# One semaphore count in the attention loop: which exponential the value product waits for

**Trace summary.** The page is one execution under the profiler, slowest core; times in us unless marked ns, Lnnn a source line. Parts: engine busy times, 40 slices in busy tenths (PEclk is TensorE's granted clock), DMA queues, the critical chain, the costliest instruction groups (busy, mean ns, idle before and its releaser), DMA issues.

```text
span 4275.2 us, 30420 instructions; the slowest of 8 cores (4257.9 to 4275.2 us)
## 1 busy us (share of the span) xinstructions
PE 2637.4 (62%) x12032; PEld 965.2 (23%) x12032; DVE 770.1 (18%) x1587; ACT 1027.8 (24%) x609; POOL 51.5 (1%) x64
## 2 busy tenths in 40 slices
PE   7777555555555555555555555555169995179994
PEld 3332111111111111111111111111134442134442
DVE  2221000000000000000000000000643335643335
ACT  0002333333333333333433333433000000000000
POOL 0000000000000000000000000000000000000000
PEclk9887555555555555555555555555579997589997
DMA  6551000000000000000000000000324452234442
GB/s 83 77 79 30 0 0 0 0 0 0 1 0 0 0 0 0 0 0 0 0 0 1 0 0 0 0 0 0 59 37 74 77 79 55 59 63 73 74 74 58
DMA packets 63111, 113.24 MB, mean 26 GB/s; under 512 B 2496, under 2 KB 23008, under 8 KB 62976
## 3 DMA queue, kind: packets, MB, share of 16 engines
q0 software_dynamic: 58368, 94.53, 14.6%
q1 hardware_dynamic: 4608, 16.78, 1.1%
HBM read 197.32 MB, written 8.39 MB: 48 GB/s over the span
## 4 chain that ended last, share of the span: by engine, by line
PE 62%; ACT 24%; DVE 7%; issue 4%; DMA 2%; DVEq 0%; ACTq 0%; POOL 0%; SPq 0%; POOLq 0%
ACT s_RC L339 24%; PE s_PS L605 21%; PE s_PS L300 12%; PE s_PS L282 11%; PE s_PS L312 10%; PE s_PS L218 4%; PE s_PS L239 3%; DMA s_RC<-xfm 1%; DVE s_RC L434 1%; PE s_PS L363 1%; DMA s_RC<-xqf 1%; DVE s_RC L642 0%; DVE s_QO L492 0%; DVE s_RC L646 0%; DVE s_RC L441 0%
## 5 line engine op out<-in xcount | busy, mean ns | idle before, releaser
L339 ACT ACTIVATE s_RC<-s_PS,s_cb 128x2048 bf16<-128x2048 f32 x512 | 1007.1, 1967 | 1620.4 <-PE s_PS L282 1620.4
L300 PE MATMUL s_PS<-s_RC,s_RB 128*64 128x512 bf16 x2048 | 519.8, 596 | 1130.3 <-ACT s_RC L339 1130.3
L605 PE MATMUL s_PS<-s_RB,s_QO 128*128 128x512 bf16 x4096 | 887.7, 380 | 9.9 <-DVE s_gates L560 9.9
L282 PE MATMUL s_PS<-s_QO,s_RA 64*128 64x512 bf16 x2048 | 511.4, 595 | 37.9 <-ACT s_RC L339 36.8
L312 PE MATMUL s_PS<-s_RC,s_ozb 128*64 128x512 bf16 x2048 | 531.9, 601 | 0.0
L605 PEld LDWEIGHTS s_PS<-s_RB,s_QO 128*128 128x128 bf16 x4096 | 401.4, 98 | 495.3 <-issue 14.6
L353 DVE CAST s_QO<-s_PS 128x1024 bf16<-128x1024 f32 x16 | 19.6, 1224 | 2555.2 <-PE s_PS L312 2555.2
L300 PEld LDWEIGHTS s_PS<-s_RC,s_RB 128*64 128x64 bf16 x2048 | 111.7, 137 | 1553.8 <-issue 1553.7
L312 PEld LDWEIGHTS s_PS<-s_RC,s_ozb 128*64 128x64 bf16 x2048 | 209.2, 167 | 201.4 <-issue 192.1
L666 ACT ACTIVATE s_tE<-s_tB 128x1 f32<-128x1 f32 x16 | 3.2, 203 | 991.6 <-DVE s_tB L658 991.6
L623 DVE SCALAR_TENSOR_TENSOR s_RB<-s_PS,s_gates,s_RA 128x1024 f32<-128x1024 f32 x128 | 164.3, 1283 | 278.4 <-PE s_PS L605 278.4
(11 more groups left out here) (74 smaller groups left out, 519.1 us busy)
## 6 DMA issues: line engine op xcount, KB each, us to landing
s_RB<-ew POOLq DMA_DIRECT2D x32, 2048.0 KB, 16.7
s_RC<-xfm POOLq DMA_DIRECT2D x16, 1024.0 KB, 11.0
s_RC<-xtm SPq DMA_DIRECT2D x16, 512.0 KB, 3.6
y<-s_RC SPq DMA_DIRECT2D x16, 512.0 KB, 2.6
s_RC<-xqf POOLq DMA_DIRECT2D x4, 1024.0 KB, 16.1
s_RC<-wkT POOLq DMA_DIRECT2D x1, 2048.0 KB, 18.0
s_RC<-wvT POOLq DMA_DIRECT2D x1, 2048.0 KB, 17.7
s_RC<-wqT POOLq DMA_DIRECT2D x1, 2048.0 KB, 17.6
```

The costliest lines, as they stand in the source:

```text
L282: ins = t.matmul(PS[:, head * 1024 + qc * 512: head * 1024 + (qc + 1) * 512], RA[rows, c * SQ + kc * 128: c * SQ + (kc + 1) * 128], QO[row ...
L300: t.matmul(PS[orow, 2048 + qc * 512: 2048 + (qc + 1) * 512], RB[:, kcp * D + hh * 64: kcp * D + (hh + 1) * 64], P[:, head * 1024 + qc * 51 ...
L339: sc.activation(pbuf(kc % 2), PS[:, 0:2048], AF.Exp, bias=cb3[:, :], scale=0.125).then_inc(sE, 1)
L605: ins = t.matmul(PS[:, pb + jh * 512: pb + (jh + 1) * 512], QO[:, dc * TOK + t_i * 128: dc * TOK + (t_i + 1) * 128], wbuf(par)[:, dc * 102 ...
```

**Old kernel.**

- Time, median of 3 runs: 4341.43 us (4278.3 to 4514.51)
- Profiled execution, its own time: 4276.76 us
- Its span on the slowest core: 4275.2 us (8 cores: 4257.9 to 4275.2)
- PE busy: 2637.4 us (62%)
- ACT busy: 1027.8 us (24%)
- DVE busy: 770.1 us (18%)
- Mean granted TensorE clock, cores: 0.668 to 0.675 of full speed
- Line 339 (ACT): busy, idle before it: 1007.1 us, 1620.4 us
- Line 300 (PE): busy, idle before it: 519.8 us, 1130.3 us
- Line 312 (PE): busy, idle before it: 531.9 us, 0.0 us
- Line 282 (PE): busy, idle before it: 511.4 us, 37.9 us

**Computes.**

```python
q = (x @ Wq.T).reshape(N, S, H, hd).transpose(0, 2, 1, 3)
k = (x @ Wk.T).reshape(N, S, H, hd).transpose(0, 2, 1, 3)
v = (x @ Wv.T).reshape(N, S, H, hd).transpose(0, 2, 1, 3)
energy = jnp.einsum('nhqd,nhkd->nhqk', q, k)
attn = jax.nn.softmax(energy / jnp.sqrt(jnp.float32(hd)), axis=3)
out = jnp.einsum('nhql,nhld->nhqd', attn, v)
...
x = _layernorm(x + attention(x), axis=-1)
x = _layernorm(x + moe(x), axis=-1)
```

**Change tried.** The products with P of step kc-1 wait for `exp_need` exponentials instead of `exp_need + 1`, that is for the one of step kc-1 and no longer for the one of step kc. Nothing else differs.

```diff
                     def ftPV(t, c=c, kcp=kcp, exp_need=exp_need, ve_need=ve_need):
-                        t.wait_ge(sE, exp_need + 1)
+                        t.wait_ge(sE, exp_need)
                         if ve_need > 0:
                             t.wait_ge(vE, ve_need)
                         emit_pvz(t, c, kcp, kcp == 0, False).then_inc(tV, 1)
```

**Forecast.** Attention was bounded by the chain of exponential, scores and hand-overs: sixteen pairs of 31 steps plus ends, with 1648 us of rest, made 3396 us at half clock, 3188 us at full; swinging between them, 3270 us, range 3170 to 3420 us.

**Effect.** The edit saved 24.9% of the run time.

The kernel after takes 3222.22 us, median of 9 runs, against 4330.27 us of 10 runs of the kernel before. The ratio is 0.7513, with a 95% interval of 0.7487 to 0.7539: a quarter of the time is gone. Some executions of any of these kernels come out some per cent longer, with one die or both at a lower clock; medians hold them, ratios leave them out, and so do all profiles here but the one of experiment 3.

What follows compares the result with a forecast made beforehand.

Steps and rivals of the forecast that it cites:

- The products leave the chain nearly whole: Attention step: products with P, 1.92 us at half clock, fit in the 2.11 us from exponential's start to next matmul.
- 3.25 us a step at half clock, 2.88 us at full clock: Attention step: 2.11 us plus scores' start to next exponential, 1.13 us at half clock, 0.77 us at full clock.
- the sum for half clock: Whole kernel at half clock: 16 x (31 x 3.25 + 8.5) = 1748 us, with the rest of 1648 us 3396 us.
- Attention will swing between the two levels: TensorE's clock in attention: expected to swing between half and full, more often full, giving 3270 us.
- the full-clock sum: Whole kernel at full clock: 16 x (31 x 2.88 + 7) = 1540 us, together 3188 us.
- The end of a pair of heads: End of each of sixteen pairs: 10.5 us before, of which 8.5 us stay at half clock; 7 us at full.
- The way to the other side: Exponential and eight matmuls writing PSUM served one after other: step stays 5.16 us, time 4275 us; chance within 2%: 0.015.

Runs made afterwards that it cites:

- experiment 3: Kernel after, with seven of the eight products with P left out in 30 of 32 steps: median 3433.56 us, ratio 0.8014; its profiled execution took 3525.65 us.

**Why the prediction was right, and where it was off.**

The prediction of 3270 us, with a range of 3170 to 3420 us, held: 3222.22 us, ratio 0.7513.

**The main cause, shown.** A step here is one key tile: scores, exponential, and the matmuls that read P, the exponential's result. These products with P waited for an exponential whose result they do not read, so TensorE stood idle through the whole exponential and then did all its work while ScalarE stood idle. Asking for one exponential less puts the products beside the next exponential. The step went from 5.16 us to 2.87 us, the exponential itself stayed at 1967 ns, and all outside attention stayed at 1648 us. The granted clock of TensorE in attention rose with it, from 0.54 to 0.95. It is a two-part gain, and four kernels make the table (time, ratio to before):

| | near half clock | near full clock |
|---|---|---|
| products wait for the next exponential | 4276.76 us, 1 | 3719.39 us, 0.8683 |
| products run beside it | 3433.56 us, 0.8014 | 3221.82 us, 0.7513 |

The upper right is the old kernel with eight matmuls by zero in the wait of 30 of 32 steps, the lower left the new one with seven of the eight products left out in 30 of 32 steps (with four left out it took 3433.52 us); the upper left had a mean clock of 0.54, the lower left of 0.51, the right ones 0.97 and 0.95. That the lower left holds for all eight products was not run as a kernel of its own, but the few steps of the new kernel at half clock have all eight in them and take the same 3.31 us. Overlap alone takes 0.20 of the time (about 843 us), and the clock on top another 0.05 (about 212 us). Taken the other way round, the clock alone is worth 0.13 (557 us) and the overlap after it 0.12 (498 us). The parts do not add up to one pair of numbers because the clock can shorten only matmuls that stand on the chain: 2.9 us a step in the old order, the 1 us of scores in the new one.

**"The products leave the chain nearly whole": right.** This was the step on which the forecast rested. I had set 1.92 us of products at half clock against 2.11 us from the exponential's start to the next scores. In the kernel after, the chain has the exponential, 0.14 us, scores of 0.62 us and hand-overs, and no product. With one or with four products left in the step, both at half clock, the time was the same 3433 us, and with all eight at half clock TensorE still waited 0.41 us for the end of the exponential.

**"3.25 us a step at half clock, 2.88 us at full clock": right, the first a little low.** Measured were 3.30 us (denominator products left out, half clock) and 2.87 us. The missing 0.05 us is a reading: I took 1.13 us from the scores' start to the exponential from the chain, where the scores' piece begins only when the products before it end, at 1503.55. The timeline of the kernel before has them start earlier, 1.20 us before the exponential at 1504.68:

```profile
1503.48 1.04 PE L282 MATMUL s_PS<-s_QO,s_RA 64*128 64x512 bf16 x4
```

That is 25 us in the sum for half clock, 3396 us, where about 3433 us were measured; the rest comes from the end of a pair of heads, put at 8.5 us there and mostly 9.65 us in the kernel without denominator products. Both steps could be read before the change: the pieces that stay on a chain keep their length when others leave it, and a kernel that swings between two clock levels shows each piece at both. On the longest piece, the Trainium skill, page "ScalarE: Activation LUTs", section "What ACT_TABLE_LOAD costs", gives about 1990 ns for a 2048-wide activation with a pointer as bias; the trace has 1967 ns, about 1% less.

**"Attention will swing between the two levels": wrong, in the direction of too slow.** It had put 82 us on top of the full-clock sum of 3188 us, and attention held the full level but for the ends of pairs and the first one to three steps behind them: 27 of 496 steps took 3.22 to 3.31 us, about 11 us in all. I took the swing from the old kernel, where full clock lasted two steps. But there, a step at full clock was 3.87 us with about 1.6 us of matmuls and a wait of 2.27 us before the products; the new one is 2.87 us with the same 1.6 us and a wait of 1.28 us. The clock was 1.00 in the other steps and fell only around the end of a pair of heads, where TensorE waits 2.6 us for the copies: mean 0.95. That the clock follows the work in the waits, and not the order, was shown from both sides: zero-weight matmuls in the wait of the old order brought it from 0.54 to 0.97 and the time to 3719.39 us, and fewer products in the new order brought it from 0.95 to 0.51 and the time up to 3433.52 us. The Trainium skill, page "TensorE: Matmul & The Clock Gate", section "What's actually happening", says that "the default state is throttled, and activity releases the throttle". Both runs agree that more work brings the higher level and less work the lower; on a default they say nothing.

**The end of a pair of heads: mis-sized.** My term for full clock was 7 us for it, which gave 3188 us in all. From the last exponential of one pair to the first of the next the trace has 1060.95 - 1052.16 = 8.79 us, and the mean of all 15 is 8.78 us. With it the sum is 16 x (31 x 2.88 + 8.8) + 1648 = 3217 us, within 4 us of the span of 3220.3 us. The clock in this stretch was 0.82, so part of the end ran at half clock; I had taken it at full. So the forecast came out 48 us high: the swing stood in it with 82 us and was worth about 11, and the ends were priced 29 us too low. That the two errors partly cancel is luck; with the ends put right the forecast would have been 3299 us, still in its range.

**The way to the other side, the exponential hindered by matmuls that write PSUM beside it: did not happen.** Its mean was 1967 ns alone and 1967 ns with eight matmuls beside it.

**Left open.** With only the denominator products put back behind the next exponential the kernel took 3532.12 us at a clock of 0.92, where I had expected more half clock. With the denominator products left out instead, the clock was 0.51. The length of TensorE's wait alone does not decide it. At full clock both kernels wait about 1.7 us a step: the one without denominator products was at half clock after its second such wait, the other stayed at full clock in most steps (timelines, two rows of the first and one of the second):

```profile
377.98 0.61 PE L282 MATMUL s_PS<-s_QO,s_RA 64*128 64x512 bf16 x4 [1.71 <-ACT s_RC L339]
380.86 1.04 PE L282 MATMUL s_PS<-s_QO,s_RA 64*128 64x512 bf16 x4 [1.67 <-ACT s_RC L339]
```

```profile
1500.54 0.63 PE L314 MATMUL s_PS<-s_RC,s_ozb 128*64 128x512 bf16 x4 [1.72 <-ACT s_RC L342]
```

The second has twelve matmuls in a step of 3.44 us, the first eight in one of 2.87 us. The runs show on which side each kernel falls, and give no rule that would tell it beforehand.

**What to carry to other kernels.**

For every wait ask what the waiting instruction reads or overwrites, and count from there: a wait that is one too high breaks nothing, and here cost a quarter of the time; the sign of it in the profile was that two engines with work for each other were never busy at once, with the idle time of the first ended by the second and the other way round. When the overlap is worth it, work out the step at both levels of TensorE's clock from rows at either level, and treat the level as a question of its own. A matmul that stands off the chain is not free to remove: leaving out four of eight in 30 of 32 steps here made the kernel 212 us slower, because the clock fell.

**What the runs showed of the hardware that I had not expected.**

- Useless work can pay for itself: 3840 matmuls with zero weights made the old kernel faster, ratio 0.8683.
- Small differences in work tip the level for the whole of attention: four products of eight gave 0.51, and so did one of eight; all eight gave 0.95, and after the dip at the start of attention (0.67 from 370 to 375 us) the rows from 380 us have 1.00 again. It isn't always one or the other: with the denominator products alone behind the next exponential the mean was 0.92, and stretches of 100 us had 0.86 to 0.95.
- The busy share of TensorE tells little on the clock by itself: from 400 to 1900 us it was 817 us of 1500 in the kernel before at a clock of 0.54, 839 us in the kernel after at 0.95, and 911 us at 0.51 in the one without denominator products:

```profile
400.00:1900.00 1500.00, 816.93 (x3552) 232.86 (x3552) 31.48 (x162) 569.67 (x291) 0.00 (x0) 0.54 0.00 0
```

```profile
400.00:1900.00 1500.00, 838.87 (x5960) 282.60 (x5962) 52.45 (x270) 956.60 (x488) 0.00 (x0) 0.95 0.00 1
```

```profile
400.00:1900.00 1500.00, 911.20 (x3648) 180.52 (x3648) 45.48 (x234) 846.06 (x431) 0.00 (x0) 0.51 0.00 0
```

(The rows of before, after and the kernel without denominator products, in this order. Columns: window, its length, busy time of PE, PEld, DVE, ACT and POOL, each with its instructions, then granted clock, DMA share, GB/s.)
